# A two-layer graph network with expert and capacity blocks on one core: the records' scatter staged in a loop, and the attention pass's small tiles moved between memories

## The chip, the cores and the metric

The kernel runs on one core of one Trainium2 chip. It is timed in device microseconds (us), lower is better. A time is one execution of the whole program; the median over runs is compared.

## The reference, cut to what matters

A graph of 3125 nodes with 256 features and 50000 edges (`src`, `dst`, sorted by `dst`) passes through four residual blocks, each on the layer norm of what came before:

```python
x = x + gin(layernorm(x))         # agg[dst] += x[src]; four linear layers, batch norm, elu
x = x + experts(layernorm(x))     # 8 experts, the best 2 of each node
# graph attention, 4 heads, h = layernorm(x):
v = h @ W; el = v @ Wl.T; er = v @ Wr.T
e = exp(leaky_relu(el[src] + er[dst], 0.2))
w = e / segment_sum(e, src)[src]
x = x + elu(segment_sum(w[:, hd] * v[dst], src) + b)   # for each head hd
x = x + capacity_ffn(layernorm(x))                     # the best half of the nodes
```

The first block sums over edges by `dst`. The attention sums over the same edges by `src`, so the edges have to be put into another order between the two.

## The kernel before, in words

Every engine's instructions are written out by hand, with semaphores between the engines. The work is cut into blocks (`nc.Block()`). At the end of each block all five engines meet: GpSimd collects the others' arrivals and then lets all of them go, itself included. No engine starts the next block before GpSimd has come to the end of this one. The blocks that matter here:

1. **Aggregation** (about 0 to 545 us). GpSimd gathers the node rows of 128 edges at a time, TensorE multiplies them with one-hot matrices.
2. **The four layers** (545 to 971 us). TensorE multiplies, ScalarE and VectorE evict and normalise. Beside this GpSimd begins to write *records*: for each tile of 128 edges (392 tiles, `T1`) one indirect DMA (`record`, L590) scatters 128 records of 8 bytes, (place in a block of source nodes, destination node), from the tile `rec` in SBUF to `rec_d` in device memory, to rows named by the column `posd[:, t]` in SBUF. `posd` is ready at `s_pos`. 224 of the 392 are issued in this block (`EDGES_EARLY`), as straight code.
3. **The experts** (971 to 1532 us). A loop over 56 tiles of 128 slots. GpSimd stores each result tile (`store`, L972) when ScalarE has evicted it, and behind each store issues 3 more records (`PER_TILE`). `yv` has two buffers, so ScalarE's result waits for the store of two tiles ago.
4. **The attention's projections** (1532 to 1631 us).
5. **The attention's edges** (1631 to 2170 us). 104 steps (`NS`) of 4 tiles of 128 edges (`HT`). In each step GpSimd gathers for each tile the rows of 69 numbers (er, v, 1) of its 128 destinations with one indirect DMA (L1473; the indices are a column of `recs` in SBUF; the gathers run up to 4 steps ahead). VectorE makes the one-hots of the source places (`one_hots`, L1520), TensorE turns them (`turn`, into `psOT`), ScalarE copies them out, TensorE picks el of each edge with them (`pick`, into `psE`), VectorE adds er (`sums`, L1530) and applies leaky relu in two instructions (`fifth` L1534, `leaky` L1538), ScalarE takes the exponential (L1486), VectorE weighs the rows with it (`weigh`, L1543), TensorE sums them by source (`scatter`, into `psS`), and VectorE adds the sums to `acc` (`accumulate`, L1554). The order on each engine is software-pipelined over steps: `one_hots` and `turn` are for step n+3, `pick` for n+2, `sums` to `exps` for n+1, `accumulate` for n-1.
6. **The last block** (2170 us to the end).

In block 5 the iota row that `one_hots` compares with, the sums `zz` and the weights `pp` lie in PSUM, and `psOT`, `psE`, `zz` and `pp` have one buffer each.

Of the kernel before, what the change touches and what calls it, by code (L numbers as in the profile page):

```python
# [29 lines left out]
F32 = mybir.dt.float32  # L30
F16 = mybir.dt.float16
I32 = mybir.dt.int32
# [78 lines left out]
def program(nc, a, out):  # L111
    with ExitStack() as ctx:
# [406 lines left out]
        EDGES_EARLY = 224  # L519
        PER_TILE = (T1 - EDGES_EARLY) // T2  # L520
        assert EDGES_EARLY + PER_TILE * T2 == T1
# [11 lines left out]
        s_blkst = sem("s_blkst")  # L533
        s_sc = [sem("s_sc0"), sem("s_sc1")]
# [43 lines left out]
        with ExitStack() as p2:  # L578
# [336 lines left out]
        with ExitStack() as p3:  # L915
# [36 lines left out]
            @block.gpsimd  # L952
            def _(pool):
                ch = Chain(pool, s_c3[0])
                nc.gpsimd.memset(ones3[:, :], 1.0)
                ch.step(nc.gpsimd.memset(later3[:, :], 1.0))
                ch.step(nc.gpsimd.affine_select(out=later3[:, :], in_=later3[:, :], compare_op=ALU.is_gt, fill=0.0,
                                                base=0, pattern=[[1, PB]], channel_multiplier=-1))
                pool.sem_inc(s_k3, 1)

                pool.wait_ge(s_slot, 1)
                for b in range(NB):
                    for k in range(K2):
                        j = b * K2 + k
                        pool.indirect_dma_start(
                            out=xs_d, out_offset=bass.IndirectOffsetOnAxis(ap=slot_i[:, j:j + 1], axis=0),
                            in_=xn2[:, b, :], in_offset=None).then_inc(s_scx, 16)


                def store(t, i):  # L970
                    pool.wait_ge(s_yv, 1 + t + 1)
                    pool.dma_start(y_d[t * 128:(t + 1) * 128, :], yv[:, i, :]).then_inc(s_yst[i], 16)  # L972
# [5 lines left out]
                for i in range(2):  # L978
                    pool.wait_ge(s_sc[i], 16 * (T1 // 2))
                for i in range(2):  # L980
                    pool.wait_ge(s_yst[i], 16 * (T2 // 2))
# [328 lines left out]
        zf = at("zf", 160 * KB, [128, HT, NH])  # L1310
# [11 lines left out]
        s_zf = sem("s_zf")  # L1322
        s_p = sem("s_p")
        s_V = sem("s_V")
        s_io = sem("s_io")
# [130 lines left out]
        with ExitStack() as p5:  # L1456
            psOT = p5.enter_context(nc.psum_tensor("psOT", [PB, HT * 128], F32))
            psE = p5.enter_context(nc.psum_tensor("psE", [128, HT, NH], F32))
            psP = p5.enter_context(nc.psum_tensor("psP", [128, 2, HT, NH], F32))
            iota_ps = p5.enter_context(nc.psum_tensor("iota_ps", [128, PB], F32))  # L1460
            zz, pp = psP[:, 0, :, :], psP[:, 1, :, :]
# [16 lines left out]
            def _(act):  # L1478
                def copy_turned(n, s):
                    act.wait_ge(s_ot, n + 1)  # L1480
                    act.wait_ge(s_el, n + 1)
                    nc.scalar.activation(ohT[:, s % 2, :], psOT[:, :], ACT.Copy).then_inc(s_otc, 1)  # L1482

                def exps(n, s):
                    act.wait_ge(s_lk, n + 1)
                    nc.scalar.activation(pp, zz, ACT.Exp).then_inc(s_p, 1)  # L1486
# [21 lines left out]
            def _(dve):  # L1508
# [3 lines left out]
                nc.vector.tensor_copy(iota_ps[:, :], iota[:, 0:PB]).then_inc(s_io, 1)  # L1512
                dve.wait_ge(s_io, 1)
# [4 lines left out]
                def one_hots(n, s):  # L1518
                    dve.wait_ge(s_sct, n + 1)
                    nc.vector.tensor_tensor(  # L1520
                        oh3[:, s, :, :], iota_ps[:, :].unsqueeze(1).to_broadcast([128, HT, PB]),
                        place[:, bass.ds(n * HT, HT)].unsqueeze(2).to_broadcast([128, HT, PB]),
                        ALU.is_equal).then_inc(s_oh3, 1)

                def sums(n, s, loads):

                    dve.wait_ge(s_el, n + 3)
                    for j in range(HT):
                        dve.wait_ge(s_g3[s * HT + j], 16 * loads)
                    nc.vector.tensor_tensor(zz, psE[:, :, :], g3[:, s, :, 0:NH], ALU.add).then_inc(s_z, 1)  # L1530

                def fifth(n, s):
                    dve.wait_ge(s_z, n + 3)
                    nc.vector.tensor_scalar(zf[:, :, :], zz, 0.2, None, ALU.mult).then_inc(s_zf, 1)  # L1534

                def leaky(n, s):
                    dve.wait_ge(s_zf, n + 1)
                    nc.vector.tensor_tensor(zz, zf[:, :, :], zz, ALU.max).then_inc(s_lk, 1)  # L1538

                def weigh(n, s):  # L1540
# [5 lines left out]
                        pp.unsqueeze(3).to_broadcast([128, HT, NH, VW]), ALU.mult).then_inc(s_V, 1)  # L1546
# [9 lines left out]
                def step(n, s, at_, g=None):  # L1556
# [3 lines left out]
                    if not isinstance(n, int) or 0 <= m < NS:  # L1560
                        sums(m, (s + 1) % BODY, m // BODY + 1 if isinstance(n, int) else g + 1 + (s + 1) // BODY)
                    if not isinstance(n, int) or n >= 1:
                        accumulate(n - 1, (s - 1) % BODY, at_, range(0, 1))
                    if not isinstance(n, int) or 0 <= m < NS:
                        fifth(m, (s + 1) % BODY)
                    if not isinstance(n, int) or n >= 1:
                        accumulate(n - 1, (s - 1) % BODY, at_, range(1, 2))
                    if not isinstance(n, int) or 0 <= m < NS:
                        leaky(m, (s + 1) % BODY)
                    if not isinstance(n, int) or n >= 1:  # L1570
                        accumulate(n - 1, (s - 1) % BODY, at_, range(2, HT))
# [24 lines left out]
            def _(pe):  # L1596
# [4 lines left out]
                def turn(n, s):  # L1601
                    pe.wait_ge(s_oh3, n + 1)
                    if not isinstance(n, int) or n >= 1:
                        pe.wait_ge(s_otc, n)
                    for j in range(HT):
                        last = nc.tensor.transpose(psOT[:, 128 * j:128 * (j + 1)], oh3[:, s, j, :], ident[:, :])  # L1606
                    last.then_inc(s_ot, 1)

                def pick(n, s, at_):

                    pe.wait_ge(s_otc, n + 1)
                    wait_apart(pe, s_z, n + 2, s_tick[2])
                    for j in range(HT):
                        last = nc.tensor.matmul(psE[:, j, :], ohT[:, s % 2, 128 * j:128 * (j + 1)],  # L1614
# [310 lines left out]
```

## Time and profile before

| | |
|---|---|
| median of 3 runs | 2465.74 us (2465.51 to 2469.32) |
| the profiled execution | 2465.51 us, span 2463.8 us, mean granted TensorE clock 0.782 |
| busy: TensorE, VectorE, ScalarE, GpSimd | 1830.9, 1503.1, 627.6, 1366.1 us |
| records, gathers of block 5 | 392 in 390.3 us, 416 in 394.7 us |

The span is from the first to the last instruction in the profile; the execution's own time is 1.7 us more. In the profile PE is TensorE's matmuls, PEld its weight loads, DVE is VectorE, ACT is ScalarE, POOL is GpSimd, SP issues DMAs. Busy shares are of the whole span and average over blocks with different limits, so the rows below are taken block by block. For an indirect DMA the POOL row is the time in which GpSimd makes its descriptors; the transfer comes after.

### The profile page before, as it was taken

What the parts mean: (1) busy time and instruction counts of PE and PEld (TensorE: products, weight loads), DVE (VectorE), ACT (ScalarE), POOL (GpSimd) and SP (SyncE); (2) the same over time, 40 slices, a digit from 0 to 9 for tenths busy, and PEclk for the clock granted to TensorE, in tenths of its full rate; (3) what the DMA queues carried; (4) which work ended last, traced back from release to release, by engine and by line L of the source; (5) the groups of instructions that cost most, each with busy time, mean ns of one, the idle gap of its engine ahead of it and who ended that gap; (6) DMA issues with size and microseconds to landing.
All of it is one profiled execution on the core that took longest, in us unless ns stands there. A gap on an engine that the chain in (4) does not pass through costs nothing. (4 is left out here: it accounts for less than half of the span.)

```text
span 2463.8 us, 37004 instructions
## 1 busy us (share of the span) xinstructions
PE 1830.9 (74%) x9564; PEld 1302.2 (53%) x9565; DVE 1503.1 (61%) x3319; ACT 627.6 (25%) x1252; POOL 1366.1 (55%) x1387
## 2 busy tenths in 40 slices
PE   2989898888998946408999996267888888711687
PEld 2777676663443436305666664155566666511366
DVE  7666644446657738732333333548777777778698
ACT  4000000004547635432333332131111111111342
POOL 3777777753777720273454445847777777732000
PEclk8555555658998977558999998569998889855799
DMA  7333333342000044321111111331111111300100
GB/s 225 106 105 102 104 105 106 104 124 77 1 1 1 1 126 140 97 75 43 35 39 37 37 39 35 86 75 28 28 29 28 28 29 28 27 6 0 26 26 28
DMA packets 112947, 144.03 MB, mean 58 GB/s; under 512 B 46660, under 2 KB 82372, under 8 KB 112764
## 3 DMA queue, kind: packets, MB, share of 16 engines
q0 software_dynamic: 60160, 86.81, 14.7%
q1 hardware_dynamic: 52729, 56.58, 7.5%
q8 instruction: 20, 0.33, 0.1%
q14 instruction: 38, 0.31, 0.0%
HBM read 114.00 MB, written 29.18 MB: 58 GB/s over the span
## 5 line engine op out<-in xcount | busy, mean ns | idle before, releaser
L497 PE MATMUL psA<-oh,G 128*128 128x128 f32 x1568 | 439.1, 444 | 66.2 <-DMA G<-xn_d,gat_i 32.1
L590 POOL DMA_INDIRECT rec_d<-rec,posd x392 | 390.3, 996 | 167.0 <-issue 124.5
L1473 POOL DMA_INDIRECT g<-tab_d,recs x416 | 394.7, 949 | 148.7 <-issue 126.5
L312 POOL DMA_INDIRECT G<-xn_d,gat_i x392 | 377.3, 963 | 145.6 <-issue 137.8
L497 PEld LDWEIGHTS psA<-oh,G 128*128 128x128 f32 x1568 | 346.9, 309 | 158.3 <-issue 94.4
L1622 PE MATMUL psS<-vv,oh 128*125 128x260 f32 x832 | 286.4, 490 | 95.3 <-DVE acc L1554 95.3
L814 PE MATMUL psZ<-z,W 128*128 (+1 forms) x1344 | 264.0, 359 | 26.8 <-DVE z L728 26.8
L447 DVE TENSOR_TENSOR accT<-accT,psA 128x256 f32 x392 | 164.8, 421 | 167.3 <-PE psA L497 141.3
L1622 PEld LDWEIGHTS psS<-vv,oh 128*125 128x125 f32 x832 | 158.8, 223 | 193.5 <-DVE acc L1554 166.4
L632 ACT ACTIVATE z<-psZ,vec 128x500 f32 (+2 forms) x112 | 70.7, 633 | 639.2 <-PE psZ L807 529.3
L1219 PE MATMUL psH<-we,xh 128*128 x1344 | 215.2, 310 | 0.6 <-issue 0.5
L814 PEld LDWEIGHTS psZ<-z,W 128*128 128x128 f16 x1344 | 124.5, 98 | 166.3 <-issue 39.1
L1554 DVE TENSOR_TENSOR acc<-acc,psS 125x260 f32 x416 | 176.5, 424 | 33.1 <-PE psS L1622 1.6
L1219 PEld LDWEIGHTS psH<-we,xh 128*128 128x128 f16 x1344 | 130.9, 98 | 60.9 <-issue 8.2
L1482 ACT ACTIVATE ohT<-psOT 125x512 f32<-125x512 f32 x104 | 62.1, 597 | 354.9 <-PE psOT L1606 354.9
L1543 DVE TENSOR_TENSOR vv<-g,psP 128x1040 f32<-128x1040 f32 x104 | 127.9, 1230 | 23.2 <-PE psS L1622 17.0
L1135 DVE SCALAR_TENSOR_TENSOR hv<-psH,sl 128x384 f32<-128x384 f32 x112 | 57.5, 513 | 130.2 <-ACT sl L1014 130.2
L1129 DVE SCALAR_TENSOR_TENSOR xh<-psTx,xh 128x256 f16<-128x256 f32 x56 | 23.8, 424 | 182.5 <-ACT xh L1008 182.5
L1614 PEld LDWEIGHTS psE<-el,ohT 125*128 125x128 f32 x832 | 119.4, 208 | 13.5 <-issue 3.8
L1240 PE MATMUL psY<-we,hh 128*128 (+1 forms) x1008 | 125.3, 273 | 1.1 <-DVE hh L1142 1.1
L972 POOL DMA_DIRECT2D y_d<-yv x56 | 32.3, 576 | 166.0 <-ACT yv L1026 166.0
L1208 PE MATMUL psTx<-ident,xs 128*128 128x128 f32 x112 | 24.8, 304 | 125.8 <-DMA xs<-xs_d 98.2
(253 smaller groups left out, 2754.0 us busy)
## 6 DMA issues: line engine op xcount, KB each, us to landing
raw<-in_L_ffn_w SPq DMA_DIRECT2D x16, 682.0 KB, 9.6
xs_d<-zero SPq DMA_DIRECT2D x1, 7168.0 KB, 23.9
xs<-xs_d SPq DMA_DIRECT2D x56, 128.0 KB, 2.0
y_d<-yv POOLq DMA_DIRECT2D x56, 128.0 KB, 2.0
g<-tab_d,recs POOLq DMA_INDIRECT x416, 2.5
G<-xn_d,gat_i POOLq DMA_INDIRECT x392, 2.7
rec_d<-rec,posd POOLq DMA_INDIRECT x392, 2.1
raw<-in_L_ffn_w SPq DMA_DIRECT2D x16, 384.0 KB, 10.0
```

The lines of the kernel that those rows point to most:

```text
L312: pool.indirect_dma_start(out=G[:, i, :], out_offset=None, in_=xn_d, in_offset=bass.IndirectOffsetOnAxis(ap=gat_i[:, t:t + 1], axis=0)).th ...
L447: nc.vector.tensor_tensor(accT[:, :, bass.ds(at_[i], WIN)], accT[:, :, bass.ds(at_[i], WIN)], psA[i // 2][:, i % 2, :, :], ALU.add).then_i ...
L497: last = nc.tensor.matmul(psA[i // 2][:, i % 2, h, :], G[:, i, 128 * h:128 * (h + 1)], oh[:, i, :], start=True, stop=True)
L590: pool.indirect_dma_start(out=rec_d.rearrange("p (t r) -> (p t) r", r=2), out_offset=bass.IndirectOffsetOnAxis(ap=posd[:, t:t + 1], axis=0 ...
L814: last = nc.tensor.matmul(psZ[m % 4][:, 0:w], W[l][:, sw, k, ms], halves(l, k, c * CW, w)[sh], start=(n == 0), stop=(n == len(terms) - 1))
L1219: last = nc.tensor.matmul(psH[2 * w3 + q][:, 0:HC[q]], xh[:, i, sx, 128 * k:128 * (k + 1)], weights(e, 2 * w3 + k, sw, q * HQ, HC[q]), sta ...
L1240: last = nc.tensor.matmul(psY[:, :], hh[0:KP[m], i, sh, 128 * m:128 * (m + 1)], weights(e, 4 + n, sw, (m - 3 * n) * D, D)[0:KP[m], :], sta ...
L1473: pool.indirect_dma_start(out=g3[:, n % BODY, j, :], out_offset=None, in_=tab_d, in_offset=bass.IndirectOffsetOnAxis(ap=recs[:, t, 1:2], a ...
L1543: nc.vector.tensor_tensor(vv[:, s % 2, :, :].rearrange("p j (h f) -> p j h f", h=NH), g3[:, s, :, NH:RW].unsqueeze(2).to_broadcast([128, H ...
L1554: nc.vector.tensor_tensor(b, b, psS[j][:, :], ALU.add).then_inc(s_ac, 1)
L1614: last = nc.tensor.matmul(psE[:, j, :], ohT[:, s % 2, 128 * j:128 * (j + 1)], el[:, bass.ds(at_[j] * NH, NH)], start=True, stop=True)
L1622: last = nc.tensor.matmul(psS[j][:, :], oh3[:, s, j, :], vv[:, s % 2, j, :], start=True, stop=True)
```

## The change

Two parts. The records: before each four of them GpSimd copies their indices and their data into small tiles `stp` and `str_` (two buffers), waits for the copies, and the indirect DMAs read from there. That makes their addresses constant, so they stand in loops. Block 2 now issues the records of R1 - LATE = 37 rounds of 8, 296 instead of 224; block 3 issues the other 96, four behind each of the first 24 stores, and none behind the last 32. Block 5: `psOT` and `psE` get two buffers in PSUM each, and for this the iota row, `zz` and `pp` move to SBUF, where `zz` and `pp` get two buffers; `fifth` and `leaky` become one instruction (scalar_tensor_tensor).

```diff
-        EDGES_EARLY = 224
-        PER_TILE = (T1 - EDGES_EARLY) // T2
+        stp = at("stp", 1 * KB + 4704, [128, 2, HT], I32)
+        str_ = at("str_", 1 * KB + 4736, [128, 2, HT, 2], I32)
+        LATE = 12
...
-            def record(pool, t):
-                pool.indirect_dma_start(
-                    out=rec_d.rearrange("p (t r) -> (p t) r", r=2),
-                    out_offset=bass.IndirectOffsetOnAxis(ap=posd[:, t:t + 1], axis=0),
-                    in_=rec[:, t, :], in_offset=None).then_inc(s_sc[t % 2], 16)
+            def stage(pool, g, h):
+                nc.gpsimd.tensor_copy(stp[:, h, :], posd[:, bass.ds(g * TPR + h * HT, HT)])
+                nc.gpsimd.tensor_copy(str_[:, h, :, :], rec[:, bass.ds(g * TPR + h * HT, HT), :]).then_inc(s_stg, 1)
+                pool.wait_ge(s_stg, g * 2 + h + 1)
+                pool.sem_inc(s_halves, 1)
+                for j in range(HT):
+                    pool.indirect_dma_start(
+                        out=rec_d.rearrange("p (t r) -> (p t) r", r=2),
+                        out_offset=bass.IndirectOffsetOnAxis(ap=stp[:, h, j:j + 1], axis=0),
+                        in_=str_[:, h, j, :], in_offset=None).then_inc(s_sc[h], 16)
...
-                for t in range(EDGES_EARLY):
-                    record(pool, t)
+                stage(pool, 0, 0)
+                stage(pool, 0, 1)
+                with loop(nc, pool, 1, R1 - LATE) as g:
+                    for h in range(2):
+                        pool.wait_ge(s_sc[h], g * (16 * HT))
+                        stage(pool, g, h)
...
-                for t in range(T2):
-                    store(t, t % 2)
-                    for j in range(PER_TILE):
-                        record(pool, EDGES_EARLY + t * PER_TILE + j)
+                with loop(nc, pool, 0, LATE) as g:
+                    for i in range(2):
+                        store(g * 2 + i, i)
+                        pool.wait_ge(s_sc[i], (g + (R1 - LATE)) * (16 * HT))
+                        stage(pool, g + (R1 - LATE), i)
+                with loop(nc, pool, LATE, T2 // 2) as g:
+                    for i in range(2):
+                        store(g * 2 + i, i)
...
-        zf = at("zf", 160 * KB, [128, HT, NH])
+        zz = at("zz", 160 * KB, [128, 2, HT, NH])
+        pp = at("pp", 160 * KB + 128, [128, 2, HT, NH])
...
-            psOT = p5.enter_context(nc.psum_tensor("psOT", [PB, HT * 128], F32))
-            psE = p5.enter_context(nc.psum_tensor("psE", [128, HT, NH], F32))
-            psP = p5.enter_context(nc.psum_tensor("psP", [128, 2, HT, NH], F32))
-            iota_ps = p5.enter_context(nc.psum_tensor("iota_ps", [128, PB], F32))
-            zz, pp = psP[:, 0, :, :], psP[:, 1, :, :]
+            psOT = [p5.enter_context(nc.psum_tensor(f"psOT{i}", [PB, HT * 128], F32)) for i in range(2)]
+            psE = [p5.enter_context(nc.psum_tensor(f"psE{i}", [128, HT, NH], F32)) for i in range(2)]
...
-                        oh3[:, s, :, :], iota_ps[:, :].unsqueeze(1).to_broadcast([128, HT, PB]),
+                        oh3[:, s, :, :], iota[:, 0:PB].unsqueeze(1).to_broadcast([128, HT, PB]),
...
-                    nc.vector.tensor_tensor(zz, psE[:, :, :], g3[:, s, :, 0:NH], ALU.add).then_inc(s_z, 1)
-
-                def fifth(n, s):
-                    dve.wait_ge(s_z, n + 3)
-                    nc.vector.tensor_scalar(zf[:, :, :], zz, 0.2, None, ALU.mult).then_inc(s_zf, 1)
-                def leaky(n, s):
-                    dve.wait_ge(s_zf, n + 1)
-                    nc.vector.tensor_tensor(zz, zf[:, :, :], zz, ALU.max).then_inc(s_lk, 1)
+                    nc.vector.tensor_tensor(zz[:, s % 2, :, :], psE[s % 2][:, :, :], g3[:, s, :, 0:NH], ALU.add).then_inc(s_z, 1)
+                def leaky(n, s):
+                    dve.wait_ge(s_z, n + 3)
+                    z = zz[:, s % 2, :, :]
+                    nc.vector.scalar_tensor_tensor(z, z, 0.2, z, ALU.mult, ALU.max).then_inc(s_lk, 1)
...
-                        pp.unsqueeze(3).to_broadcast([128, HT, NH, VW]), ALU.mult).then_inc(s_V, 1)
+                        pp[:, s % 2, :, :].unsqueeze(3).to_broadcast([128, HT, NH, VW]), ALU.mult).then_inc(s_V, 1)
```

In VectorE's step `leaky` now stands between the second and the third of the four `accumulate` instructions. TensorE's `turn` waits for ScalarE's copy of two steps ago instead of the last one, and `pick` for the `sums` of two steps ago.

## Rows read from the trace of the kernel before

**Rows 1.** Busy time by stretch (stretch, length, each engine's busy us, clock, DMA).

```profile
545.00:971.30 426.30, 354.47 (x1768) 186.31 (x1768) 273.85 (x537) 226.09 (x344) 226.76 (x225) 0.89 0.15 46
...
1637.00:2170.20 533.20, 434.03 (x2069) 324.55 (x2069) 397.34 (x936) 83.46 (x210) 391.54 (x413) 0.88 0.19 28
```

**Rows 2.** The waits of POOL (total us, times, longest; POOLq is its sequencer).

```profile
POOL ones L955 <- POOLq L578: 87.5, 1, 87.5
```

**Rows 3.** Timeline of POOL in block 2 (start us, us), first and last record of 224.

```profile
588.16 1.02 POOL L590 DMA_INDIRECT rec_d<-rec,posd  x1 [42.43 <-DVE posd L703]
...
883.01 0.96 POOL L590 DMA_INDIRECT rec_d<-rec,posd  x1 [0.30 <-issue]
```

**Rows 4.** Groups of POOL's instructions (count, busy us, mean ns, idle before).

```profile
L590 POOL DMA_INDIRECT rec_d<-rec,posd x392 | 390.3, 996 | 167.0 <-issue 124.5 <-DVE posd L703 42.4
...
L957 POOL TENSOR_SCALAR_AFFINE_SELECT later<-later 128x125 f32<-128x125 f32 x1 | 0.3, 294 | 0.1
...
L296 POOL IOTA iotaT<- 104x4 f32 x1 | 0.1, 139 | 0.1
```

**Rows 5.** Timeline in block 2, one longer record and the VectorE instruction beside it.

```profile
706.38 0.68 DVE L720 SCALAR_TENSOR_TENSOR yb<-eb,yb 128x500 f32<-128x500 f32 x1 [0.45 <-ACT yb L644]
706.44 1.47 POOL L590 DMA_INDIRECT rec_d<-rec,posd  x1 [0.30 <-issue]
```

**Rows 6.** Groups of VectorE from 915 to 971 us.

```profile
L720 DVE SCALAR_TENSOR_TENSOR yb<-eb,yb 128x500 f32<-128x500 f32 (+1 forms) x24 | 14.4, 608 | 5.5 <-ACT yb L644 5.1 <-DVE x L771 0.4
L728 DVE SCALAR_TENSOR_TENSOR z<-yb,z 128x500 f32 (+1 forms) x24 | 13.6, 606 | 0.0
...
L771 DVE TENSOR_TENSOR x<-x,b 125x6400 f32<-125x6400 f32 x1 | 6.8, 6824 | 0.0
```

**Rows 7.** Timeline of block 3 (POOL): two stores, then the last store and record.

```profile
1138.00 0.57 POOL L972 DMA_DIRECT2D y_d<-yv  x1 [2.07 <-ACT yv L1026]
...
1145.88 0.57 POOL L972 DMA_DIRECT2D y_d<-yv  x1 [3.45 <-ACT yv L1026]
...
1522.93 0.57 POOL L972 DMA_DIRECT2D y_d<-yv  x1
...
1527.66 0.97 POOL L590 DMA_INDIRECT rec_d<-rec,posd  x1 [0.31 <-issue]
```

**Rows 8.** Groups of instructions from 1640 to 2160 us, block 5.

```profile
L1473 POOL DMA_INDIRECT g<-tab_d,recs x411 | 389.9, 949 | 125.2 <-issue 125.2
...
L1543 DVE TENSOR_TENSOR vv<-g,psP 128x1040 f32<-128x1040 f32 x103 | 126.6, 1229 | 23.2 <-PE psS L1622 17.0 <-issue 6.0
...
L1520 DVE TENSOR_TENSOR oh<-iota_ps,place 128x500 f32<-128x500 f32 x102 | 68.4, 671 | 0.0
```

**Rows 9.** Timeline of two steps of block 5: VectorE's two long instructions, POOL's gathers beside them.

```profile
1799.10 1.23 DVE L1543 TENSOR_TENSOR vv<-g,psP 128x1040 f32<-128x1040 f32 x1
...
1799.88 0.94 POOL L1473 DMA_INDIRECT g<-tab_d,recs  x1 [0.30 <-issue]
...
1803.44 0.67 DVE L1520 TENSOR_TENSOR oh<-iota_ps,place 128x500 f32<-128x500 f32 x1
1803.63 0.95 POOL L1473 DMA_INDIRECT g<-tab_d,recs  x1 [0.30 <-issue]
...
1805.11 1.24 DVE L1543 TENSOR_TENSOR vv<-g,psP 128x1040 f32<-128x1040 f32 x1 [0.99 <-issue]
...
1806.13 0.94 POOL L1473 DMA_INDIRECT g<-tab_d,recs  x1 [0.30 <-issue]
...
1809.65 1.23 DVE L1543 TENSOR_TENSOR vv<-g,psP 128x1040 f32<-128x1040 f32 x1
...
1809.88 0.94 POOL L1473 DMA_INDIRECT g<-tab_d,recs  x1 [0.31 <-issue]
```

**Rows 10.** Groups of the last block: VectorE's product of two SBUF tiles beside POOL, its sum after.

```profile
L1781 DVE TENSOR_TENSOR og<-acc,den 125x1280 f32<-125x1280 f32 x5 | 15.1, 3092 | 0.0
...
L1795 DVE TENSOR_TENSOR x<-x,eg 125x1280 f32<-125x1280 f32 x5 | 7.5, 1492 | 0.2
```

More of the change, by code:

```diff
@@ L518, in program @@
         posd = at("posd", 1 * KB + 3136, [128, T1], I32)
-        EDGES_EARLY = 224
-        PER_TILE = (T1 - EDGES_EARLY) // T2
-        assert EDGES_EARLY + PER_TILE * T2 == T1
+        stp = at("stp", 1 * KB + 4704, [128, 2, HT], I32)
+        str_ = at("str_", 1 * KB + 4736, [128, 2, HT, 2], I32)
+        LATE = 12
         blk_d = dram("blk_d", (1, T3), I32)
@@ L533, in program @@
         s_blkst = sem("s_blkst")
+        s_stg = sem("s_stg")
         s_sc = [sem("s_sc0"), sem("s_sc1")]
@@ L970, in store @@
                 def store(t, i):
-                    pool.wait_ge(s_yv, 1 + t + 1)
-                    pool.dma_start(y_d[t * 128:(t + 1) * 128, :], yv[:, i, :]).then_inc(s_yst[i], 16)
-                for t in range(T2):
-                    store(t, t % 2)
-                    for j in range(PER_TILE):
-                        record(pool, EDGES_EARLY + t * PER_TILE + j)
-                for i in range(2):
-                    pool.wait_ge(s_sc[i], 16 * (T1 // 2))
+                    wait_apart(pool, s_yv, 1 + t + 1, s_halves)
+                    pool.dma_start(y_d[bass.ds(t * 128, 128), :], yv[:, i, :]).then_inc(s_yst[i], 16)
+                with loop(nc, pool, 0, LATE) as g:
[6 more added lines that the diff above has]
+                        store(g * 2 + i, i)
+                for h in range(2):
+                    pool.wait_ge(s_sc[h], 16 * HT * R1)
                 for i in range(2):
@@ L1321, in program @@
         s_lk = sem("s_lk")
-        s_zf = sem("s_zf")
         s_p = sem("s_p")
         s_V = sem("s_V")
-        s_io = sem("s_io")
         s_sct = sem("s_sct")
@@ L1481, in copy_turned @@
                     act.wait_ge(s_el, n + 1)
-                    nc.scalar.activation(ohT[:, s % 2, :], psOT[:, :], ACT.Copy).then_inc(s_otc, 1)
+                    nc.scalar.activation(ohT[:, s % 2, :], psOT[s % 2][:, :], ACT.Copy).then_inc(s_otc, 1)
                 def exps(n, s):
                     act.wait_ge(s_lk, n + 1)
-                    nc.scalar.activation(pp, zz, ACT.Exp).then_inc(s_p, 1)
+                    nc.scalar.activation(pp[:, s % 2, :, :], zz[:, s % 2, :, :], ACT.Exp).then_inc(s_p, 1)
                 def step(n, s):
@@ L1511, in _ @@
                 dve.wait_ge(s_bl, 16)
-                nc.vector.tensor_copy(iota_ps[:, :], iota[:, 0:PB]).then_inc(s_io, 1)
-                dve.wait_ge(s_io, 1)
                 dve.sem_inc(s_V, 4)
@@ L1561, in step @@
                         sums(m, (s + 1) % BODY, m // BODY + 1 if isinstance(n, int) else g + 1 + (s + 1) // BODY)
+                    halves_ = range(HT // 2), range(HT // 2, HT)
                     if not isinstance(n, int) or n >= 1:
[L1563 to L1567, printed above, removed]
+                        accumulate(n - 1, (s - 1) % BODY, at_, halves_[0])
                     if not isinstance(n, int) or 0 <= m < NS:
@@ L1570, in step @@
                     if not isinstance(n, int) or n >= 1:
-                        accumulate(n - 1, (s - 1) % BODY, at_, range(2, HT))
+                        accumulate(n - 1, (s - 1) % BODY, at_, halves_[1])
                     if not isinstance(n, int) or 0 <= n + 3 < NS:
@@ L1602, in turn @@
                     pe.wait_ge(s_oh3, n + 1)
-                    if not isinstance(n, int) or n >= 1:
-                        pe.wait_ge(s_otc, n)
+                    if not isinstance(n, int) or n >= 2:
+                        pe.wait_ge(s_otc, n - 1)
                     for j in range(HT):
-                        last = nc.tensor.transpose(psOT[:, 128 * j:128 * (j + 1)], oh3[:, s, j, :], ident[:, :])
+                        last = nc.tensor.transpose(psOT[s % 2][:, 128 * j:128 * (j + 1)], oh3[:, s, j, :], ident[:, :])
                     last.then_inc(s_ot, 1)
@@ L1611, in pick @@
                     pe.wait_ge(s_otc, n + 1)
-                    wait_apart(pe, s_z, n + 2, s_tick[2])
+                    wait_apart(pe, s_z, n + 1, s_tick[2])
                     for j in range(HT):
-                        last = nc.tensor.matmul(psE[:, j, :], ohT[:, s % 2, 128 * j:128 * (j + 1)],
+                        last = nc.tensor.matmul(psE[s % 2][:, j, :], ohT[:, s % 2, 128 * j:128 * (j + 1)],
                                                 el[:, bass.ds(at_[j] * NH, NH)], start=True, stop=True)
```

## The prediction

> **What bounds the kernel now.** I read the busy time by stretch first [rows 1]. TensorE looks like the bound of the span, but the change touches three places where GpSimd matters, so its own waits come next. In block 5 GpSimd is busy 391.5 of 533.2 us, and the groups of that block say why it is the bound there all the same: behind each gather's 949 ns stands 125.2/411 = 0.305 us of issue, and its row names no other releaser [rows 8]. A gather every 1.253 us, 416 of them, is 521 us, nearly the whole block; a step of four takes 5.01 us. VectorE and TensorE wait inside it. In block 2 GpSimd is not the bound, but it closes the block: it comes to the meeting of the engines 87.5 us before it is let go [rows 2]. That is its whole cover, and the reader should see that it can be used up. In block 3 GpSimd waits for ScalarE before each store, 2.07 and 3.45 us in turn [rows 7].
>
> **A term that both parts need.** One record in block 2 takes 1.47 us where a quiet one takes 0.97 [rows 3, 5]. A scalar_tensor_tensor of VectorE with both inputs in SBUF started 0.06 us before it and ended at 707.06, 0.62 us into the record. The record is longer by 0.50. So it did its first 0.12 us and then stood until VectorE's instruction had ended. I read this as GpSimd's read of the index column being held off; VectorE's later instructions inside the same record cost it nothing. In block 5 no long VectorE instruction has two SBUF inputs (the iota row and `pp` are in PSUM), and gathers beside them stay at 0.94 to 0.95 [rows 9]. The change gives `one_hots`, `weigh` and `leaky` two SBUF inputs each.
>
> The Trainium skill ("SBUF — State Buffer", section "Who interferes with whom") says that a VectorE instruction with two SBUF inputs contends with a GpSimd instruction that reads SBUF, and with one that only writes it not. By that rule, the trace agrees with the held-off record.
>
> **Records in block 2.** GpSimd starts at 588.16 and its last of 224 records ends at 883.98: 295.8 us [rows 3]. At 0.97 + 0.30 = 1.27 us for a quiet one that is 285, so stops like the one above cost 11 in all. Now it issues 296.
>
> - 72 more records at 1.27: 91.6 us, against a cover of 87.5 [rows 2]: 4 us over already, before any staging.
> - Stops of the added stretch, up to 971: `x<-x,b` runs 6.8 us with two SBUF inputs [rows 6]; one record or copy meets it, 6. Behind it the pairs of L720 and L728, 48 instructions of 0.61 us with two SBUF inputs, lie in 48 us. A read at a chance moment waits the sum of their squares over twice the stretch, 48 x 0.61 x 0.61 / 96 = 0.19 us; some 35 reads: 7. Together 13.
> - Staging, 74 times: two copies, the wait for them, the registers of the loop and of the moving slices. The trace has no copy on GpSimd. The nearest small instructions take 0.139 (104x4) and 0.294 us (128x125, reads and writes) [rows 4]. Below: two of the small ones and one issue gap that overlaps with nothing, 0.28 + 0.15 = 0.4. Above: two of 0.29, and an issue gap of 0.30 for each of them as a record has: 1.2. The copies have only 4 and 8 numbers, so they are nearer to the small one, but they add a wait, register work and reads that VectorE can hold off. I take 0.7: 52 us.
>
> Sum: 4 + 13 + 52 = 69 us by which GpSimd now comes late to the meeting, and since it is the one that releases the others, block 3 starts that much later for all. Bounds 4 + 0 + 30 = 34 and 4 + 13 + 89 = 106. Nothing of block 3 can begin meanwhile. The wait for `s_sc[h]` asks for records issued a half (over 5 us) ago and costs nothing.
>
> **Records in block 3.** Each of the first 24 tiles gains one record and a staging: 1.27 + 0.7 = 1.97 us, within the smaller wait of 2.07 [rows 7], so it is hidden, with little over. If staging costs 1.2, a pair of tiles still gains 4.9 against 2.07 + 3.45 = 5.5, and the two buffers of `yv` even that out. At the end the records behind the last store go: the last record starts 4.7 us after the last store [rows 7], and the block ends by its landing. -5 us.
>
> **Block 5.** What it removes: a VectorE instruction of 16 numbers per step and waits of TensorE and ScalarE on single buffers. All of it lies under GpSimd's chain of gathers [rows 8], so it is worth 0; if that cover were gone, the instruction would be worth some 0.2 us in each of 104 steps. The iota copy ahead of the first step is worth 0.3 us at most; I leave it out. What it adds: stops of the bound itself. Per step `weigh` takes 1.229 and `one_hots` 0.671 us [rows 8]. With no fixed phase a gather waits (1.229 x 1.229 + 0.671 x 0.671) / (2 x 5.01) = 0.196 us, times 416 = 81 us: upper bound. Counted in two steps of the trace, with the read 0.12 us after each gather's start [rows 9]: 1800.00 in the `weigh` that ends 1800.33, 0.33; 1803.75 in the `one_hots` that ends 1804.11, 0.36; 1806.25 in the one that ends 1806.35, 0.10; the other gathers of the two steps start clear of them: 0.79 per two steps, 41 us over 104. The next `weigh` shows a long hit, 0.88 at 1810.00. Since VectorE starts a step when the last gather lands, the phase is not chance, and once gathers are late it will be tied closer. I take 60, the middle of 41 and 81; below, 0 if tensor_tensor does not hold the read off. `leaky` is too short to count. A step becomes 5.6 us, GpSimd stays the bound, and TensorE, VectorE and ScalarE get more slack, not less.
>
> **Sum.** 2465.5 (the profiled execution, which is 0.2 below the median) + 69 - 5 + 60 = 2589.5, say **2590 us**.
>
> **Rivals.**
>
> 1. *A tensor_tensor does not stop the gathers.* All stops I can date come from scalar_tensor_tensor; `weigh` and `one_hots` are tensor_tensor. For it: no row has one beside an indirect DMA. Against: beside GpSimd's tensor work a tensor_tensor of 1280 numbers with two SBUF inputs takes 3092 ns, another one 1492 without it [rows 10], so this form uses the shared read as well. Block 5 then keeps its time and `x<-x,b` stops nobody: 2465.5 + 63 - 5 = 2523. The Trainium skill, same page and section, reports that a probe found tensor_copy stalling DMAs issued by GpSimd but not tensor_tensor, and infers that making descriptors needs the write interface, which tensor_tensor leaves free; the index read is what that inference leaves out.
> 2. *Staging is cheap*: its copies hide behind the descriptors in progress and small constant tiles make a record faster, so that GpSimd meets the 383 us from 588 to 971, at 5.18 us for each half of four. Against: four quiet records alone are 5.09. 2465.5 - 5 + 60 = 2520.
> 3. *Staging costs 1.2 us or more*: 2465.5 + 106 - 5 + 60 = 2627, and above 1.4 us block 3's first 24 tiles become GpSimd's too.
> 4. *The phase in block 5 is chance*: 81 in place of 60, 2611. I count it with the forecast.
> 5. *Faster than before.* It needs one mechanism in one place: a record with its share of staging at or below 1.29 us, so that block 2 stays covered, while the gathers are not stopped. What is left is the 5 us at the end of block 3: 2460.5. It decides at 1.29 us per record; 1.27 is its quiet time without any staging.
>
> **Chances.** Forecast with number 4: 0.62. Number 1: 0.18. Number 2: 0.07. Number 3: 0.09. Number 5: 0.03, and 0.01 for something between that cancels out. The forecast's own range is 2536 (34 - 5 + 41) to 2632 (staging at 1.0 makes block 2's term 91; 91 - 5 + 81). For 8 in 10 I reach down to number 1 with staging at 0.55, 2512, and up to 2645, into number 3. 0.2% of this kernel is 5 us, about what a measurement of it can tell from no change. Faster by more than that 0.03, within it 0.02, slower 0.95.
>
> **What would show it.** The number of records in block 2 is 296; POOL's idle time at the end of the block (87.5 before) is gone, and all others wait for POOLq there; the block's end moves from 971 to about 1040. The start of four records repeats at 5.8 us there. Block 3 takes about 556 us, with ScalarE's waits for stores unchanged. In block 5 gathers average about 1.09 us with a tail up to 2.2, POOL's issue stays 0.305, and the block is about 593 us; VectorE's waits for gathers grow. If gathers stay at 949 ns, number 1 holds. I am wrong on staging if the pace in block 2 is not 5.5 to 6.1 us, and wrong in the reading of the profile if block 2 ends later than GpSimd's last record, or if block 5 gets slower with gathers at their old duration.

## The result, and the profile after

The median of the changed kernel is 2624.77 us over four runs (2622.04 to 2626.28), that of the kernel before on the same chip 2466.47 (2465.51 to 2469.32). The ratio is 1.0638 [1.062, 1.0656]: 158 us slower. The forecast was 2590 us, 124 us slower; the time lies inside the range, and the change costs 158 us where 124 were summed. The profiled execution took 2622.28 us, its span is 2620.7.

The busy time by stretch answers to [rows 1]; the columns are the same, and the stretches end where GpSimd lets the others go.

```profile
545.70:1065.10 519.40, 355.61 (x1768) 187.32 (x1768) 274.44 (x537) 226.13 (x344) 339.98 (x445) 0.83 0.13 38
1065.10:1624.10 559.00, 408.44 (x2958) 296.07 (x2958) 213.58 (x528) 188.52 (x418) 200.32 (x253) 0.86 0.18 54
...
1723.00:2326.60 603.60, 469.43 (x2080) 363.81 (x2080) 391.14 (x834) 87.91 (x211) 460.00 (x416) 0.81 0.18 27
```

In both traces I took the time from one of GpSimd's releases to the next. The span grows by 156.9 us, and it sits in two blocks:

| block | before | after | difference | predicted |
|---|---|---|---|---|
| 2, the four layers | 426.1 | 519.4 | +93.3 | +69 |
| 3, the experts | 560.9 | 559.1 | -1.8 | -5 |
| 5, the attention's edges | 538.7 | 603.7 | +65.0 | +60 |
| 1, 4 and 6 together | | | +0.4 | 0 |

TensorE, VectorE and ScalarE do the same number of instructions in block 2 for as long as before (354.5, 273.9 and 226.1 us then). What is new there is that they wait. The waits around the end of block 2 (engine, line, what it waited for, us, times, longest):

```profile
ACT L1003 <- PEq L579: 95.7, 1, 95.7
...
PE psTx L1189 <- DVE xn L1081: 94.5, 1, 94.5
DVE bst L1072 <- PEq L579: 90.6, 1, 90.6
...
POOL ones L966 <- POOLq L579: 6.2, 1, 6.2
```

The 87.5 us that GpSimd waited [rows 2] are 6.2 now. The name PEq behind VectorE and ScalarE is only who arrived among them at that time. TensorE waited too: its 94.5 us run on until VectorE has made the first result of block 3. GpSimd's timeline shows who was working until the end (it answers to [rows 3]):

```profile
592.94 0.96 POOL L597 DMA_INDIRECT rec_d<-str__1722,stp  x1 [0.31 <-issue]
593.89 0.20 POOL L592 COPY stp<-posd 128x4 int32<-128x4 int32 x1
594.02 0.19 POOL L593 COPY str__1722<-rec 128x8 int32<-128x8 int32 x1
595.01 0.98 POOL L597 DMA_INDIRECT rec_d<-str__1722,stp  x1 [0.79 <-POOL str__1722 L593]
596.29 0.96 POOL L597 DMA_INDIRECT rec_d<-str__1722,stp  x1 [0.30 <-issue]
...
917.90 6.37 POOL L592 COPY stp<-posd 128x4 int32 x1 [1.07 <-DMA rec_d<-str__1722,stp]
...
1058.00 0.95 POOL L597 DMA_INDIRECT rec_d<-str__1722,stp  x1 [0.30 <-issue]
1065.14 0.20 POOL L966 MEMSET ones<- 128x125 f32 x1 [6.18 <-POOLq L579]
```

A half of four records takes 5.88 us where nothing disturbs it (593.89 to 599.78): four records with their issue gaps, 5.07, and 0.81 for the staging. The copies themselves end 0.33 us after the first one began; the larger part is the handover, 0.79 us from the copies' end to the record, where a record behind a record waits 0.30. Over all 74 halves the pace is 471.1 / 74 = 6.37 us. The groups of GpSimd from 588 to 1060 us say where the rest comes from (count, busy us, mean ns, idle before):

```profile
L597 POOL DMA_INDIRECT rec_d<-str__1722,stp x296 | 300.2, 1014 | 130.1 <-issue 70.8 <-POOL str__1722 L593 58.7 <-DMA rec_d<-str__1722,stp 0.6
L592 POOL COPY stp<-posd 128x4 int32 (+1 forms) x74 | 26.0, 352 | 43.1 <-DVE posd L714 41.8 <-DMA rec_d<-str__1722,stp 1.1
L593 POOL COPY str__1722<-rec 128x8 int32 (+1 forms) x74 | 18.2, 246 | 0.0
```

58.7 us of handover are in the second column of waits. The copies take 352 and 246 ns on average against 0.20 and 0.19 us undisturbed, and the copy of 6.37 us above shows how: it lies beside this instruction of VectorE, with two SBUF inputs, and ends 0.06 us after it (924.27 and 924.21):

```profile
917.39 6.82 DVE L782 TENSOR_TENSOR x<-x,b 125x6400 f32<-125x6400 f32 x1
```

Block 3 answers to [rows 7]. Two stores among the first 24, then the last store and what follows it:

```profile
1239.51 0.58 POOL L983 DMA_DIRECT2D y_d<-yv  x1 [1.21 <-ACT yv L1041]
...
1246.02 0.58 POOL L983 DMA_DIRECT2D y_d<-yv  x1
...
1616.40 0.54 POOL L983 DMA_DIRECT2D y_d<-yv  x1 [3.61 <-ACT yv L1041]
1624.21 0.14 POOL L1390 MEMSET row<- 125x25 f32 x1 [7.26 <-POOLq L122]
```

Of the cover of 2.07 + 3.45 us per pair, 1.2 to 1.4 are left: nearly used up, but it held. ScalarE's waits for `psY` are 96.0 us before and after.

Block 5 answers to [rows 8]. The group of the gathers and three of VectorE's from 1730 to 2310 us:

```profile
L1484 POOL DMA_INDIRECT g<-tab_d,recs x412 | 456.2, 1107 | 125.6 <-issue 125.6
...
L1549 DVE TENSOR_TENSOR vv<-g,pp 128x1040 f32<-128x1040 f32 x102 | 126.1, 1236 | 23.0 <-PE psS L1625 17.0 <-issue 6.0
L1529 DVE TENSOR_TENSOR oh<-iota,place 128x500 f32<-128x500 f32 x102 | 68.6, 673 | 0.0
...
L1539 DVE TENSOR_TENSOR zz<-psE,g 128x16 f32<-128x16 f32 x103 | 17.9, 174 | 142.6 <-DMA g<-tab_d,recs 94.6 <-PE psE L1617 47.6
```

The gathers take 1107 ns in place of 949; issue is unchanged at 0.305 us each, VectorE's two long instructions last as long as before, and VectorE's wait for gathers is 97.0 us over the whole block (53.3 before). One step's timeline shows the mechanism (it answers to [rows 9]):

```profile
1851.50 0.68 DVE L1529 TENSOR_TENSOR oh<-iota,place 128x500 f32<-128x500 f32 x1
...
1856.83 0.67 DVE L1529 TENSOR_TENSOR oh<-iota,place 128x500 f32<-128x500 f32 x1
```

```profile
1850.58 0.94 POOL L1484 DMA_INDIRECT g<-tab_d,recs  x1 [0.30 <-issue]
1851.83 1.16 POOL L1484 DMA_INDIRECT g<-tab_d,recs  x1 [0.30 <-issue]
1853.29 0.95 POOL L1484 DMA_INDIRECT g<-tab_d,recs  x1 [0.30 <-issue]
...
1857.04 1.28 POOL L1484 DMA_INDIRECT g<-tab_d,recs  x1 [0.30 <-issue]
```

The gather of 1851.83 reaches its read at 1851.95; the `one_hots` ends at 1852.18, 0.23 later, and the gather is 0.22 longer than its neighbours. The one of 1857.04 reads at 1857.16, the `one_hots` ends at 1857.50: 0.34 and 0.34. The same count over all 416 gathers: 60 start inside a `one_hots` and lose 0.12 us or more each, 22.0 us together; 54 start inside a `weigh` and lose 42.7 us. Each loses what is left of VectorE's instruction 0.12 us after the gather's start, to within 0.02 us. The sum, 64.7, is the block's 65.0. A gather that starts first loses nothing, even where its first 0.12 us end inside the instruction (14 beside `one_hots`, 2 beside `weigh`). The kernel before is the counter-test: there 164 gathers start inside a `one_hots` or a `weigh`, which have one SBUF input each, and none loses more than 0.01 us.

### The profile page after: what moved, and what is told of

It reads as the page before. It is cut to its first block and busy times, and to the rows that moved or that the text cites. A ratio compares the mean times of both kernels' runs of the same rounds, so it can differ in the third digit from the quotient of the medians.

```text
span 2620.7 us, 37949 instructions
## 1 busy us (share of the span) xinstructions
PE 1861.2 (71%) x9564; PEld 1336.1 (51%) x9565; DVE 1496.4 (57%) x3214; ACT 631.6 (24%) x1252; POOL 1480.6 (56%) x1583
## 5 line engine op out<-in xcount | busy, mean ns | idle before, releaser
L1484 POOL DMA_INDIRECT g<-tab_d,recs x416 | 460.0, 1106 | 148.8 <-issue 126.5
L597 POOL DMA_INDIRECT rec_d<-str__1722,stp x392 | 393.2, 1003 | 172.5 <-issue 94.6
L497 PE MATMUL psA<-oh,G 128*128 128x128 f32 x1568 | 433.4, 438 | 73.6 <-DMA G<-xn_d,gat_i 35.7
L497 PEld LDWEIGHTS psA<-oh,G 128*128 128x128 f32 x1568 | 340.4, 303 | 166.6 <-issue 93.2
L1625 PE MATMUL psS<-vv,oh 128*125 128x260 f32 x832 | 307.9, 523 | 128.6 <-DVE acc L1560 128.6
L1625 PEld LDWEIGHTS psS<-vv,oh 128*125 128x125 f32 x832 | 180.4, 245 | 222.1 <-DVE acc L1560 183.1
L1549 DVE TENSOR_TENSOR vv<-g,pp 128x1040 f32<-128x1040 f32 x104 | 128.6, 1236 | 23.1 <-PE psS L1625 17.0
L1617 PEld LDWEIGHTS psE<-el,ohT 125*128 125x128 f32 x832 | 130.5, 224 | 13.2 <-issue 2.4
L1617 PE MATMUL psE<-el,ohT 125*128 x832 | 116.1, 263 | 1.8 <-ACT ohT L1493 1.8
```

The source lines that it names most:

```text
L497: last = nc.tensor.matmul(psA[i // 2][:, i % 2, h, :], G[:, i, 128 * h:128 * (h + 1)], oh[:, i, :], start=True, stop=True)
L597: pool.indirect_dma_start(out=rec_d.rearrange("p (t r) -> (p t) r", r=2), out_offset=bass.IndirectOffsetOnAxis(ap=stp[:, h, j:j + 1], axis=0),
L1484: pool.indirect_dma_start(out=g3[:, n % BODY, j, :], out_offset=None, in_=tab_d, in_offset=bass.IndirectOffsetOnAxis(ap=recs[:, t, 1:2], a ...
L1549: nc.vector.tensor_tensor(vv[:, s % 2, :, :].rearrange("p j (h f) -> p j h f", h=NH), g3[:, s, :, NH:RW].unsqueeze(2).to_broadcast([128, H ...
L1617: last = nc.tensor.matmul(psE[s % 2][:, j, :], ohT[:, s % 2, 128 * j:128 * (j + 1)], el[:, bass.ds(at_[j] * NH, NH)], start=True, stop=True)
L1625: last = nc.tensor.matmul(psS[j][:, :], oh3[:, s, j, :], vv[:, s % 2, j, :], start=True, stop=True)
```

## The experiments

All ratios are to the kernel before on the same chip. The length of a block is read as above.

**The two parts, each alone.** Part A is every hunk of the diff before block 5, part B is block 5.

```diff
+                with loop(nc, pool, 1, R1 - LATE) as g:      # a_only: the records; block 5 as before
...
+            zz, pp: SBUF, two buffers                        # b_only: block 5; the records as before
```

> Only the staging of the records and their new split, block 5 as before. My theory: block 2 ends 94 us later (at 1065 us in place of 971), block 3 is 2 us shorter, and block 5 keeps its 539 us, so 2466 + 92 = 2558 us. A rival, that the two parts share a cost (code in loops, a clock that falls in the pause), would show the sum of the parts away from the whole change's +158.

> Only block 5 changed. My theory: two SBUF inputs of VectorE hold off the gathers' index reads, block 5 takes 604 us in place of 539, so 2466 + 65 = 2531 us, with stops of about 43 us beside weigh and 22 us beside one_hots. The rival, that the slower block 5 in the whole change comes from its late start or from other transfers, gives less here.

a_only: 2556.3 us, 1.0366 [1.0349, 1.0383]; block 2 is 517.1 us, block 3 559.4, gathers 949 ns. b_only: 2533.47 us, 1.0274 [1.0257, 1.0291]; block 2 stays 426.5, gathers 1104 ns. The parts add up: by the medians 89 + 66 = 156 of 158 us, so neither hides under the other.

**Part B with the operands in PSUM again.** b_psum gives the iota row and `pp` back to PSUM, as one of two inputs each of `one_hots` and `weigh`; the fused `leaky` and two buffers of `psE`, `zz` and `pp` stay. `psOT` has one buffer, since its second bank goes to the iota row.

```diff
+            psOT = [p5.enter_context(nc.psum_tensor("psOT", [PB, HT * 128], F32))] * 2
+            iota_ps = p5.enter_context(nc.psum_tensor("iota_ps", [128, PB], F32))
+            pps = [psEx[i][:, 256:256 + HT * NH].rearrange("p (j h) -> p j h", h=NH) for i in range(2)]
...
-                        oh3[:, s, :, :], iota[:, 0:PB].unsqueeze(1).to_broadcast([128, HT, PB]),
+                        oh3[:, s, :, :], iota_ps[:, :].unsqueeze(1).to_broadcast([128, HT, PB]),
...
-                        pp[:, s % 2, :, :].unsqueeze(3).to_broadcast([128, HT, NH, VW]), ALU.mult).then_inc(s_V, 1)
+                        pps[s % 2].unsqueeze(3).to_broadcast([128, HT, NH, VW]), ALU.mult).then_inc(s_V, 1)
```

> As the run with block 5 changed alone, but the iota row and the weights pp are in PSUM again, with two buffers of psE, zz and pp and the fused leaky kept (psOT has one buffer, the bank goes to the iota row). My theory: no long VectorE instruction has two SBUF inputs, gathers go back to 0.945 us, block 5 to 539 us, and the time to 2466 us, no gain from the buffers since GpSimd bounds the block. Rival one, the extra cost comes from the fused leaky or from the new order of accumulate and leaky: it stays near 2531. Rival two, the buffers are worth something once the stops are gone: below 2461.

2467.49 us, 1.0004 [0.9994, 1.0013]. The gathers are back, issue as ever:

```profile
L1473 POOL DMA_INDIRECT g<-tab_d,recs x411 | 390.1, 949 | 125.3 <-issue 125.3
```

So the whole of part B's cost is where two inputs lie, and the fused instruction and the second buffers of `psE`, `zz` and `pp` are worth nothing that can be measured. (The second buffer of `psOT` is not in this run.)

**One operand at a time.** b_iota_psum moves only the iota row back (the `one_hots` lines of the diff above, with `psOT` in one buffer), b_pp_psum only `pp` (the `pps` lines).

> Block 5 changed alone, but the iota row back in PSUM (psOT has one buffer for it): one_hots has one SBUF input, weigh still two. My theory: only the stops beside weigh are left, 43 us in the whole change's trace, so about 2467 + 43 = 2510 us; the phase between the engines may move this by 15 us, since a stop at one place shifts the next gathers. If the stops came from the number of two-input instructions and not from their length, half of the 65 us would be left, 2500.

> Block 5 changed alone, but pp back in PSUM (beside psE in its banks): weigh has one SBUF input, one_hots still two. My theory: the stops beside one_hots are left, 22 us, so about 2467 + 22 = 2489 us, again to within 15 us for the phase. The two runs together should come near the 65 us of both, if the phase does not matter; where they don't, it does.

b_iota_psum, in which `weigh` alone has two SBUF inputs: 2499.33 us (2492.9 to 2505.7), 1.0125 [1.0108, 1.0142]. b_pp_psum, `one_hots` alone: 2494.29 us, 1.0116 [1.0099, 1.0133]. The group of the gathers in the first and in the second:

```profile
L1473 POOL DMA_INDIRECT g<-tab_d,recs x412 | 430.3, 1044 | 125.5 <-issue 125.5
```

```profile
L1472 POOL DMA_INDIRECT g<-tab_d,recs x410 | 417.2, 1017 | 125.0 <-issue 125.0
```

Each of the two instructions holds the gathers off by itself. 95 and 68 ns per gather are 40 and 28 us over 416, near the shares that the count gave when both act (42.7 and 22.0). But the first trace is of the slowest of its four executions, 2505.65 us. By the medians the two cost 33 and 28 us: for b_iota_psum 43 were expected, and 33 is as near to half of the 65, the number of the rival that counts instructions and not their length. The medians do not refute it. The single gathers do: in b_iota_psum those that start inside a `weigh` lose 0.01 to 1.04 us and those inside a `one_hots`, now with one SBUF input, at most 0.01; in b_pp_psum it is 0.02 to 0.51 us beside `one_hots` and at most 0.01 beside `weigh`. Each loss is again what is left of the instruction.

**Block 2's records without staging.** split296 is the kernel before with the new split: 296 records in block 2, then four behind each of the first 24 stores, in straight code from `posd` and `rec`.

```diff
-        EDGES_EARLY = 224
+        EDGES_EARLY = 296
+        PER_TILE = 4
...
-                    for j in range(PER_TILE):
+                    for j in range(PER_TILE if t < (T1 - EDGES_EARLY) // PER_TILE else 0):
```

> No staging and no loop: 296 records in straight code in block 2, four behind each of the first 24 stores in block 3. It measures the moved records without the staging. My theory: records end near 588 + 296 x 1.27 + 25 of stops = 989, the GpSimd drain before the meeting adds about 6, so block 2 ends near 995 in place of 971, block 3 is 2 to 5 us shorter: 2466 + 20 = 2486 us. If staging costs nothing, as the rival has it, this is as slow as the run with the staging, 2558.

2486.66 us, 1.0084 [1.0067, 1.0101]. Block 2 is 446.8 us, +20.7. GpSimd's timeline in block 2, and VectorE's instruction beside the long record:

```profile
586.52 1.02 POOL L590 DMA_INDIRECT rec_d<-rec,posd  x1 [40.92 <-DVE posd L703]
...
917.15 6.42 POOL L590 DMA_INDIRECT rec_d<-rec,posd  x1 [0.31 <-issue]
...
984.92 0.96 POOL L590 DMA_INDIRECT rec_d<-rec,posd  x1 [0.30 <-issue]
992.07 0.20 POOL L955 MEMSET ones<- 128x125 f32 x1 [6.18 <-POOLq L578]
```

```profile
915.90 6.84 DVE L771 TENSOR_TENSOR x<-x,b 125x6400 f32<-125x6400 f32 x1
```

This run takes the terms apart. The records last from 586.52 to 985.88, 399.4 us against 295.8 before. 72 quiet ones at 1.27 are 91.4 of the difference of 103.6, so stops are 12. One of them is this record of 6.42 us: it starts 1.25 us after a tensor_tensor with two SBUF inputs and ends 0.83 us after it, the length of a record less its first 0.12. And 6.18 us lie between the last record's end and the next block, in which the others already stand waiting. The trace has a drain instruction of GpSimd there (at L578, where the block ends), which ends at 991.82, 5.93 us after the last record. So it is not the last record's own end that closes the block. What the drain waits for is not shown.

**The loops.** staged_straight has the same copies, waits and split as part A, but every round is written out.

```diff
-                with loop(nc, pool, 1, R1 - LATE) as g:
+                for g in range(1, R1 - LATE):
```

> The records' part alone, the same copies, waits and split, but straight code in place of the loops. It tells the copies' cost from that of the loops and their registers. My theory: register work runs beside the descriptors in progress, so the loops cost next to nothing and this is as slow as the looped one, 2556 us within 8. The rival, that the dynamic slices and the back edge cost: a half takes under 5.7 us in place of 5.88 in its quiet stretch, and the time is under 2545.

2556.12 us, 1.0372 [1.0355, 1.0389], block 2 517.8 us: as a_only. The loops, their registers and moving slices cost nothing that shows.

**The copies alone.** copies_twice adds to part A, in block 2, a second pair of copies into tiles that nobody reads.

```diff
+                nc.gpsimd.tensor_copy(stq[:, :], posd[:, bass.ds(g * TPR + h * HT, HT)])
+                nc.gpsimd.tensor_copy(stw[:, :, :], rec[:, bass.ds(g * TPR + h * HT, HT), :])
```

> The records' part alone, and in block 2 each staging makes its two copies once more, into tiles that nobody reads. It parts the 0.81 us of a quiet staging into the copies and the handover from the copies' end to the first record (0.79 us in the changed kernel's trace, in place of 0.30 of issue). My theory: the handover is paid once, the extra pair costs its 0.3 to 0.4 us and what VectorE holds off, 74 times: about 30 us, 2586 us. If the copies are free and only the handover costs, 2556; if the whole 0.81 belongs to the pair, 60 us, 2616.

2574.95 us, 1.0444 [1.0427, 1.0461]; block 2 is 535.0 us, 17.9 over a_only, 0.24 for each extra pair. Its timeline:

```profile
592.99 0.20 POOL L595 COPY stq<-posd 128x4 int32<-128x4 int32 x1
593.12 0.20 POOL L596 COPY stw<-rec 128x8 int32<-128x8 int32 x1
593.25 0.19 POOL L597 COPY stp<-posd 128x4 int32<-128x4 int32 x1
593.37 0.18 POOL L598 COPY str__1722<-rec 128x8 int32<-128x8 int32 x1
594.35 0.98 POOL L602 DMA_INDIRECT rec_d<-str__1722,stp  x1 [0.79 <-POOL str__1722 L598]
```

Copies start 0.12 to 0.13 us apart, and the handover of 0.79 comes once. I had expected some 30 us for the extra copies. So of a quiet staging's 0.81 us the copies are the smaller share and the handover the larger.

**The split that fits.** a_late24 is part A with 24 rounds of 8 left to block 3, 200 records in block 2.

```diff
-        LATE = 12
+        LATE = 24
```

> The records' part alone with 24 in place of 12 rounds left to block 3, so 200 records and 50 stagings in block 2, and four records behind each of the first 48 stores. My theory: what costs is only what does not fit under block 2. 50 halves at 6.36 us are 318, and GpSimd is done near 905 + 6, ahead of the 971 of the others, while block 3 hides a staging of 0.8 and a record per tile in its 2.07 us. So block 2 ends at 971, and the time is 2466 less up to 2 for the end of block 3: 2465 us. The rival, that staged records in block 3 delay the stores and through yv ScalarE and TensorE, gives over 2475.

2466.1 us, 0.9998 [0.9988, 1.0007]; block 2 is 428.6 us, its last record ends at 906.9, and block 3 is 559.2. The staging is still paid, 50 times in block 2, and costs nothing that shows there.

**Both repairs.** repaired is the changed kernel with LATE = 24 and the PSUM lines of b_psum.

```diff
-        LATE = 12
+        LATE = 24
...
-                        oh3[:, s, :, :], iota[:, 0:PB].unsqueeze(1).to_broadcast([128, HT, PB]),
+                        oh3[:, s, :, :], iota_ps[:, :].unsqueeze(1).to_broadcast([128, HT, PB]),
```

> Both parts of the change, each with one thing altered: 24 rounds of records left to block 3 in place of 12, and the iota row and pp in PSUM. Loops, staging, the fused leaky and two buffers of psE, zz and pp stay. My theory: both losses are gone and nothing is gained, 2466 us within 0.2%. A rival, that the parts cost something together (TensorE's clock, instruction fetch), gives over 2475.

2465.29 us, 0.9996 [0.9987, 1.0006], span 2461.6. Both causes together account for all 158 us, and nothing of the change is worth anything measurable beside them.

**Two more splits.** split280 and split224x4 are split296 with other numbers of records in block 2: 280, and 224 (there the other 168 go four behind each of the first 42 stores in place of three behind all 56).

```diff
-        EDGES_EARLY = 296
+        EDGES_EARLY = 280        # split224x4: 224
```

> Straight code without staging, 280 records in block 2 and four behind each of the first 28 stores. It lies on the edge of the cover: the last record ends near 588 + 280 x 1.27 + 24 of stops = 968, just ahead of the others' 971. As I reckoned the cover in the prediction, to the end of the last record, it costs nothing: 2466 or 1 to 2 less. My theory now: GpSimd's drain at the block's end comes 6 us after its last record and counts too, block 2 ends near 975, 2468 to 2471 us.

> The kernel before with one thing altered: the 168 records of block 3 stand four behind each of the first 42 stores, so none stands behind the last ones. It measures what the shorter end of block 3 is worth, 5 us by the prediction, 1 to 2 us by the changed kernel's trace, in which the drain at the end of the block grows from 0.6 to 3.8 us. 2464.5 us; a candidate for a version ahead of both, if only by 0.1%.

split280: 2467.8 us, 1.0004 [0.9995, 1.0013]; block 2 is 429.0 us. It was to show the drain of 6 us as what ends the block. It can't: VectorE's own last instruction of the block ends at 974.66, and GpSimd's drain instruction had ended at 974.01, 4.63 us after its last record.

```profile
974.24 0.42 DVE L735 SCALAR_TENSOR_TENSOR x<-psO,x 125x256 f32<-125x256 f32 x1 [0.62 <-PE psO L831]
```

This run is inconclusive on the drain, which rests on the five kernels in which GpSimd came last (6.18 or 6.19 us in the changed kernel, a_only, staged_straight, copies_twice and split296). split224x4: 2463.4 us (2458.1 to 2465.2), 0.9987 [0.9978, 0.9996], the fastest kernel of this study, if by 0.13% only. Its block 3 is 556.5 us, 4.4 shorter:

```profile
1525.24 0.54 POOL L972 DMA_DIRECT2D y_d<-yv  x1 [3.61 <-ACT yv L1026]
1530.55 0.14 POOL L1376 MEMSET row<- 125x25 f32 x1 [4.77 <-POOLq L122]
```

## Why the prediction was right, and where its sizes were not

**Block 2, predicted 69, measured 93.3.** The mechanism was as forecast: GpSimd's cover of 87.5 us was used up, and all others wait for it. By term:

- 72 records at 1.27 us: right (quiet records take 0.96 to 0.97 and 0.30 us in every run; the product is 91.4, not 91.6).
- Stops of the added stretch, 13: 12 in split296.
- Staging, 74 x 0.7 = 52: mis-sized. It is 471.1 - 399.4 = 71.7 us, 0.97 each. I took the copies as the price and one issue gap of 0.15 beside them; a quiet staging has copies of 0.33 in all and then a handover 0.49 us longer than the usual gap, 0.81 together, and the further 0.16 each is what the copies beside VectorE's instructions add, net of stops that the records no longer meet. My upper bound, 1.2, contains it, but no row of before shows a handover, so no term of the sum stood for it.
- The cover: I compared GpSimd's last record with the meeting as though the record's end let the others go. GpSimd's drain comes first, 6.2 us, so the cover was about 81 us for records, not 87.5. This is the one step that read the profile wrongly, and the prediction had named it as such ("if block 2 ends later than GpSimd's last record"). No row of before puts the drain on a path, since there it lay inside the 87.5 us.

4 + 12 + 72 + 6 is 94 us. By the prediction's own list of signs: 296 records, the vanished idle time and the waits for the release (shown under PEq) came; a quiet half takes 5.88 us, near the 5.8 named; the mean pace of 6.37 is outside the 5.5 to 6.1 that it had set as its own test, so by that test it was wrong on the staging; the block ended at 1065 and not 1040.

**Block 3, predicted -5, measured -1.8.** That 1.97 us per tile stay hidden was right, with 1.2 to 1.4 us per pair left. The last record no longer ends the block, as said. But GpSimd's wait for the last stores and records to land is satisfied at 1618.4, and it lets go only after a drain from 1618.7 to 1622.5, 3.8 us, where it was 0.6 before. In split224x4, where the drain is 1.3 us, the block is 4.4 us shorter, near the 5 forecast.

**Block 5, predicted 60, measured 65.0.** Right in mechanism; that the size is near is partly luck. The 60 was a choice, the middle between 41 (counted) and 81 (phase by chance). The count after the fact gives 114 hits of 416. The 81 took every read inside an instruction as held off; as a gather that starts first loses nothing, chance would give (1.116 + 0.553) / 5.65 x 416 = 123 hits and (1.116 x 1.116 + 0.553 x 0.553) / (2 x 5.65) x 416 = 57 us at the new pace of four gathers, 5.65 us. So the measured sum lies above chance, not below it. The phase is tied all the same, as the prediction argued: 27 of the 54 gathers that meet a `weigh` start 0.12 to 0.14 us after it, where each loses some 0.98 us of its 1.24. Rival 4, chance at 81 us, is not what happened. Taking 16 numbers per step off VectorE at no gain was right too (b_psum).

**Rival 1, a tensor_tensor does not stop the gathers: refuted.** Its 2523 us needed gathers of 949 ns. b_iota_psum and b_pp_psum show 1044 and 1017 with one such tensor_tensor each, b_psum 949 with none, and in block 2 a single record and a single copy take 6.42 and 6.37 us beside `x<-x,b`. The Trainium skill ("SBUF — State Buffer", section "Who interferes with whom") reports a probe in which tensor_tensor did not stall GpSimd-issued DMAs, and infers as the reason that descriptors need the write interface; for an indirect DMA whose indices lie in SBUF the measurement decides, and it differs. The other sentence of that section, that a VectorE instruction with two SBUF inputs contends with a GpSimd instruction that reads SBUF, is the one that the trace agrees with, at 1017 to 1107 ns per gather against 949. Rival 2, cheap staging, is refuted by a_only (89 us for part A). Rival 3 needed 1.2 us per staging and measured is 0.97; that its 2627 us lies nearer to the 2624.77 than the forecast does is luck, since what the forecast lacked came from four terms: 20 us of staging, 6 of drain, 5 of block 5 and 3 of block 3. Rival 5 needed 1.29 us per record with its staging; it is 6.37 / 4 = 1.59.

## What to carry to other kernels

Before moving an operand from PSUM to SBUF for space or a second buffer, look at what GpSimd does beside its readers: in this kernel a VectorE instruction with two SBUF inputs (500 to 6400 numbers) held off each indirect DMA that started inside it until it had ended, and where gathers are the bound each hit is paid in full (65 us here, undone by one operand of each). Slack at a meeting of engines is a budget of so many us: compare it with the full price of the added work (record, staging, handover, drain) before choosing a split; 200 staged records fit where 296 did not, and in straight code 280 did and 296 did not. And the larger part of a staging's price is its handover, not its copies: to stage more at a time should pay it less often (no run here tries that), and not to stage saves it (split296).

## What the runs showed of the hardware that was not expected

- After the last record of block 2 GpSimd needs 6.18 or 6.19 us until it goes on, in all five kernels in which it comes last; its drain instruction ends 5.93 or 5.94 us after that record. Where it comes earlier the drain ends 4.63 (split280), 7.6 (a_late24, repaired) and 9.2 us (before) after the last record, so 6.2 is no constant. Records land 2.1 us after their issue (median, split296).
- The first record behind two copies starts 0.79 us after them; one record behind another 0.30. Twice as many copies leave the 0.79 as it is.
- Who starts first decides. In the changed kernel, b_only, b_iota_psum and b_pp_psum alike, no gather that starts before VectorE's instruction, or up to 0.02 us after it, loses anything; each one that starts 0.04 us or more after it, with its read inside, waits for its end. The fused `leaky`, in place in SBUF, has held off no gather, but it lasts 0.18 us on average, so that hardly anything of it is left 0.12 us after a later start; whether it could hold one off is open.
- The drain at the end of block 3 takes 0.6 us before, 1.3 in split224x4, 3.1 in a_late24 and repaired, 3.8 in the changed kernel, a_only and split296, 5.1 in split280. All stores and records of the block have landed when it starts. It decides the last 4 us of that block, and its cause stays open: I found nothing in the traces that orders these values.
